# Edge stage of a graph layer: the first eight turns read their rows from memory in order, ScalarE clears half of the sums, TensorE multiplies the identity

### What is the reference?

```python
h = (x @ W.T).reshape(n, H, D)
h_src, h_dst = h[src], h[dst]
alpha = einsum('ehd,hd->eh', h_src, a_src) + einsum('ehd,hd->eh', h_dst, a_dst)
enc = relu(edge_attr @ edge_W.T + edge_b).reshape(-1, H, D)
alpha = alpha + sum(enc * h_dst, axis=-1)
alpha = where(alpha >= 0, alpha, 0.2 * alpha)
ex = exp(alpha - segment_max(alpha, dst)[dst])
attn = ex / maximum(segment_sum(ex, dst)[dst], 1e-10)
out = segment_sum(h_src * attn[..., None], dst)      # by target node
```

### What does the change do?

Turns 0 to 7 are all loaded from `pre_rows`; the other 116 loaded turns are spread over the remaining 444. Before, turns 3 and 7 were the loaded ones of the first eight. The number of loaded turns and of gathers stays as it was. The loads use 11 semaphores in turn, not 6. Of the nine blocks of `sums` cleared in each of the first 11 turns, VectorE clears four and ScalarE five (by a copy of a zero). TensorE multiplies the identity by four copies of itself (128x512 float32) four times ahead of its first waits and once in each of the first 11 turns, into `ps_a`, which nobody reads before it is written anew.

```diff
@@ -1342,7 +1342,7 @@
 
 def pre_before(dims, d):
 
-    return d * dims["NP"] // dims["D"]
+    return min(d, KW) + max(0, d - KW) * (dims["NP"] - KW) // (dims["D"] - KW)
 
 
 def is_pre(dims, d):
@@ -1352,7 +1352,9 @@
 
 def pre_turn(dims, q):
 
-    return -(-(q + 1) * dims["D"] // dims["NP"]) - 1
+    if q < KW:
+        return q
+    return KW - (-(q - KW + 1) * (dims["D"] - KW) // (dims["NP"] - KW)) - 1
 
 
 def lay_out(a):
@@ -1444,6 +1446,7 @@
     R = 15
     RL = 3
     RP = 2
+    NZ = -(-NJ // LAG)
     V, A, PE = nc.vector, nc.scalar, nc.tensor
     sums = keep["sums"]
     with ExitStack() as st:
@@ -1499,6 +1502,7 @@
 
         c_in = s.sem("c_in")
         cleared = s.sem("cleared")
+        zeroed = s.sem("zeroed")
         set_up = s.sem("set_up")
         turns_in = s.sem2("turns_in", 4)
         idx_in = s.sem2("idx_in", 3)
@@ -1509,7 +1513,7 @@
         feat_in = s.sem2("feat_in", RP)
         rel_in = s.sem2("rel_in", RP)
         rows_in = s.sem2("rows_in", R)
-        RQ = 6
+        RQ = 11
         kept_in = s.sem2("kept_in", RQ)
         enc_done = s.sem("enc_done")
         enc_made = s.sem("enc_made")
@@ -1630,6 +1634,12 @@
 
             @block.tensor
             def _(pe):
+                def keep_busy(times):
+                    for m in range(times):
+                        PE.matmul(ps_a[:, 1, :].rearrange("p (b n) -> p b n", b=4), keep["ident"][:], keep["ident"][:].unsqueeze(1).to_broadcast([P, 4, P]),
+                                  start=True, stop=True, skip_group_check=True)
+
+                keep_busy(4)
                 pe.wait_ge(set_up, 1)
                 pe.wait_ge(c_in, 16 * 6)
 
@@ -1712,6 +1722,10 @@
                         pe.wait_ge(carry_made, w)
                         wait(pe, weighed, tau - LAG)
                         PE.matmul(ps_c, head_row[:], carry[:], start=True, stop=True).then_inc(carry_done, 1)
+                    if tau < LAG:
+                        keep_busy(1)
+                    if tau == LAG + 1:
+                        pe.wait_ge(zeroed, LAG)
                     if tau >= LAG + 1:
                         aggregate(tau - LAG - 1)
                     if k == 3 and 0 < w <= NW:
@@ -1785,9 +1799,14 @@
                     act.wait_ge(summed[0], d + 1)
                     A.copy(sums[:, bass.ds(j, 1), :].rearrange("p o w -> p (o w)"), ps_a[:, 0, 0:SRC_W]).then_inc(added, 1)
 
+                def clear(lo, hi):
+                    A.copy(sums[:, lo:hi, :], keep["iota_row"][:, 0:1].unsqueeze(2).to_broadcast([P, hi - lo, SRC_W])).then_inc(zeroed, 1)
+
                 rectify(0)
                 for tau in range(D + LAG + 1):
                     w, k = win(tau)
+                    if tau < LAG:
+                        clear(tau * NZ + NZ // 2, min(NJ, (tau + 1) * NZ))
                     if k == 0 and 0 < w <= NW:
                         leaked(w - 1)
                     if k == 3 and 0 < w <= NW:
@@ -1919,7 +1938,6 @@
                     V.tensor_tensor(v, v, by.unsqueeze(3).to_broadcast([P, TD, H, HD]), ALU.mult).then_inc(weighed, 1)
 
                 spreader(0)
-                NZ = -(-NJ // LAG)
                 for tau in range(D + LAG + 1):
                     w, k = win(tau)
                     if tau < D:
@@ -1929,9 +1947,10 @@
                     if tau + 1 < D:
                         spreader(tau + 1)
                     if tau < LAG:
-                        V.memset(sums[:, tau * NZ:min(NJ, (tau + 1) * NZ), :], 0.0).then_inc(cleared, 1)
+                        V.memset(sums[:, tau * NZ:tau * NZ + NZ // 2, :], 0.0).then_inc(cleared, 1)
                     if tau == LAG:
                         dve.wait_ge(cleared, 2 + LAG)
+                        dve.wait_ge(zeroed, LAG)
                     chain = k if 0 < w <= NW else KW
                     if chain == 1:
                         chain_runs(w - 1)
```

### What does the profiler show before the change?

How to read it: one execution, slowest core, us unless ns; L and a number is a source line. 1 busy time by engine, 2 the same in 40 slices (tenths; PEclk the granted TensorE clock), 3 DMA queues, 4 the chain that set the end, 5 groups by cost and what they waited for, 6 DMA issues and landing times. The chain is left out here.

```text
span 4978.1 us, 80367 instructions
## 1 busy us (share of the span) xinstructions
PE 4021.1 (81%) x22765; PEld 1889.2 (38%) x22765; DVE 2693.5 (54%) x5470; ACT 2294.1 (46%) x6074; POOL 1797.7 (36%) x1859
## 2 busy tenths in 40 slices
PE   5411798987687888888888788888876999999999
PEld 4200243322233333333333333333332666666666
DVE  7300696333566766666676667666765433333333
ACT  4200364554355555555555555555554433333333
POOL 3377101655544554554555555444541000000000
PEclk8655899999688888888888888888887699999999
DMA  7666102665555665555666565565653100000000
GB/s 212 178 216 202 40 2 73 204 204 179 158 163 164 173 172 165 169 164 165 170 174 168 165 168 170 165 169 164 173 162 98 60 2 7 8 7 7 7 7 7
DMA packets 378173, 629.74 MB, mean 127 GB/s; under 512 B 83912, under 2 KB 245063, under 8 KB 377536
## 3 DMA queue, kind: packets, MB, share of 16 engines
q1 hardware_dynamic: 277266, 356.80, 23.3%
q0 software_dynamic: 93408, 257.23, 19.3%
q10 hardware_dynamic: 7104, 11.01, 0.6%
HBM read 520.59 MB, written 104.12 MB: 125 GB/s over the span
## 5 line engine op out<-in xcount | busy, mean ns | idle before, releaser
L1628 POOL DMA_INDIRECT s_rows<-scratch_src_rows,s_idx_w x1312 | 1265.1, 964 | 1277.9 <-issue 515.2
L1836 DVE SCALAR_TENSOR_TENSOR s_enc<-s_enc,s_a_dst,s_ps_d 128x512 f32<-128x512 f32 x904 | 634.9, 741 | 268.3 <-DMA p_feats<-in_edge_f,p_tcol_i 127.0
L1691 PE MATMUL s_ps_a<-s_rows,s_hot_e 128*64 128x264 f32 x3616 | 638.2, 485 | 56.2 <-DVE s_rows L1919 36.3
L1733 ACT ACTIVATE s_enc<-s_ps_f 128x1024 f32<-128x1024 f32 x452 | 459.7, 1017 | 435.7 <-remote 194.4
L1919 DVE TENSOR_TENSOR s_rows<-s_rows,s_ps_x 128x1024 f32<-128x1024 f32 x452 | 545.7, 1207 | 9.8 <-ACT s_a_w L1764 6.9
L2284 DVE SCALAR_TENSOR_TENSOR kx_y_all<-e_ps_o,kx_gate,kx_y_all 128x256 f32 (+1 forms) x392 | 173.5, 480 | 684.6 <-PE e_ps_o L2339 684.6
L1687 PE MATMUL s_ps_a<-ke_sums,k_ident 128*128 x790 | 336.4, 513 | 206.6 <-DVE ke_sums L1912 95.1
L1912 DVE TENSOR_TENSOR ke_sums<-s_ps_a,ke_sums 128x264 f32 x509 | 218.4, 429 | 492.3 <-remote 246.9
L1778 ACT ACTIVATE s_hot_e<-k_iota_row,s_rel_w 128x64 f32<-128x64 f32 x1808 | 480.4, 338 | 0.0
L1668 PE MATMUL s_ps_s<-s_enc,s_head_sum 128*32 128x256 f32 x3616 | 348.4, 463 | 122.3 <-DVE s_enc L1836 100.8
L1786 ACT COPY ke_sums<-s_ps_a 128x264 f32 x395 | 148.9, 377 | 564.6 <-remote 299.1
(11 more groups left out here) (280 smaller groups left out, 5170.2 us busy)
## 6 DMA issues: line engine op xcount, KB each, us to landing
s_table<-scratch_dst_parts SPq DMA_DIRECT2D x904, 96.0 KB
s_rows<-scratch_pre_rows SPq DMA_DIRECT2D x124, 528.0 KB
s_relb<-scratch_rel_rows SPq DMA_DIRECT2D x226, 256.0 KB
scratch_pre_rows<-n_rows SPq DMA_DIRECT2D x62, 528.0 KB
scratch_pre_rows<-m_rows SPq DMA_DIRECT2D x62, 528.0 KB
s_rows<-scratch_src_rows,s_idx_w POOLq DMA_INDIRECT x1312
s_feat<-scratch_step_parts SPq DMA_DIRECT2D x226, 54.0 KB
s_pen_w<-scratch_pen_rows SPq DMA_DIRECT2D x228, 48.1 KB
```

Source lines behind the costliest of these rows:

```text
L1628: pool.indirect_dma_start(out=rows[:, d % R, m, :], out_offset=None, in_=scr["src_table"], in_offset=bass.IndirectOffsetOnAxis(ap=idx_w[:, ...
L1691: last = PE.matmul(ps_a[t * WN:(t + 1) * WN, sub, 0:SRC_W], hot_e[:, d % 3, 2 * sub + t, :], rows[:, d % R, 2 * sub + t, :], start=(sub == ...
L1733: A.activation(enc[:, d % 2], ps_f[:], ACT.Relu).then_inc(enc_made, 1)
L1836: V.scalar_tensor_tensor(out=enc[:, d % 2, c, :], in0=enc[:, d % 2, c, :], scalar=a_dst[:, c:c + 1], in1=ps_d[:, c, :], op0=ALU.add, op1=A ...
```

### How long did it take before?

| what | before |
|---|---|
| time, median of 3 (lowest to highest) | 4995.38 us (4986.43 to 5006.86) |
| profiled execution, time and span | 4979.88 us, 4978.1 us |
| mean granted TensorE clock | 0.854 |
| TensorE, VectorE, ScalarE, GpSimd busy | 81%, 54%, 46%, 36% of the span |
| gathers of the edge stage, issued by GpSimd | 1312, mean 964 ns |
| loads of 528 KB from `pre_rows` | 124 |
| edge stage, first and last target-row product | 1247.9 and 3774.8 us |

### Did it help?

Slower: a run takes 0.51% more time than it did.

The changed kernel takes 5024.84 us (median of 40 runs), the kernel before 5000.37 us (40 runs): a ratio of 1.0051, 95% interval 1.0037 to 1.0064. It is slower by half a per cent, where 4971 us was forecast. The profiled execution of the changed kernel has a span of 5020.0 us, that of before 4978.1 us; the gap of the two traces, 41.9 us, is larger than that of the medians, 24.5 us.

The account below looks back on a forecast made before the run. Transfers, with no engine full, were taken to bound the edge stage's first eleven turns, where the change acts. 4995 us less 24 from the fill, with nothing counted for the remaining turns, gave 4971 us, range 4950 to 4993.

Parts of the forecast that it names:

- The remaining turns have six gathered turns more among 444, spread thinly: I count nothing.: Turns behind the edge stage's first: six more gathered turns among 444 were counted as changing the time by nothing.
- The gain of the fill: Edge stage, turn 0 to turn 10: ten turns fall from 72.1 us to about 48, a gain of 24.
- The stall of turn 1: Fill, turn 1: it alone takes 25.1 of the 72.1 us of ten turns.
- the mean pace: Fill: with 24 gathers removed, the pace falls to some 4.5 to 5 us a turn.
- What holds turn 1: Turn 1: VectorE's 16.04 and 4.78 us idle put down to a DMA, probably instructions, behind the burst of gathers.
- Transfers as the limit of the fill: First eleven turns: no engine is full, transfers bound them; near 0.9 MB a turn at 234 GB/s is 3.8 us.
- The clears and the products: Fill: halved clear mostly hidden; TensorE, busy 6.31 of 10 us, has room for identity products, which may shorten the chain.
- Transfers hide most of it: Fill, each turn: halving the clear takes about 1.1 us of 2.04 off VectorE, but transfers hide most.
- The way to the other side: Fill: tables behind eight big loads, 6.9 us a turn; ten turns about 90, kernel 5013 us; slower by over 0.5%: 0.06.

### Why was the prediction wrong?

The forecast was 4971 us, 24 below the time before. The measured effect is 24.5 us the other way, a ratio of 1.0051 (1.0037 to 1.0064).

**The main cause.** While GpSimd issues gathers one right after the other (a row of gathers), TensorE's signals come late, mostly just behind the end of the row: in the mean 0.3 us after the end of an operation with no gather under way, 2.3 to 2.6 us in the third gather of a row, over 5 us in the fifth. VectorE waits for them with its products. The new choice of loaded turns makes two gathered turns follow each other without a pause more often: in the trace there are 20 rows of seven or more gathers behind turn 16, where the kernel before had 6. Beside them stand all 17 of its turns of over 8.4 us, where the kernel before had 5 such turns (the median turn takes 5.7 us), and what these turns take above 5.5 us each, 54.6 us more than before, covers what was lost behind turn 10 (49.3 us in the traces). With the new choice of loads alone the kernel took 1.0088 of the time before; with the whole change but the later loads left in their old places (the last six given up) it took 0.9990, and with the clears and the products of the identity alone 0.9996. So the places of the later loads made the loss. That it is the rows of gathers that cost is also seen, less cleanly, from breaking them: with all of the change and the third and fourth gather of each turn made to wait for the next aggregation it took 0.9699, while the same wait put on all four gathers, which leaves them in one row, took 1.0037.

**The step that failed: "The remaining turns have six gathered turns more among 444, spread thinly: I count nothing."** I looked at how many turns are gathered and not at which. The new spacing, one load in 3.83 turns, put 85 of the 116 later loads in turns that had none, and thereby joined gathered turns into rows. Of the two traces, turns 10 to 451 took 2454.8 and 2504.1 us: 49.3 us more, where I had counted nothing.

**The gain of the fill (turns 0 to 10), forecast as 24 us from 72.** The direction was right, the size was not. Ten turns took 62.5 us, a gain of 9.6. The stall of turn 1 went, as forecast: from the product of turn 0 to that of turn 1 it was 20.2 us before and 6.9 after. But the gathers of turns 8 to 10, now a row of twelve, held turn 5 for 9.39 us; the forecast had no such row. From turn 1 to turn 4 the mean pace was as forecast, 5.0 us a turn, of single turns of 8.2, 3.0 and 3.8 us. With the loads alone, and with the whole change but old places for the later loads, the fill took 56.0 and 56.3 us, against 77.7 us with clears and products alone, on the same chip: there a gain of nearly 22 us, near the 24. One trace of each is all there is.

**What holds turn 1.** In the kernel before, VectorE stood 16.04 and 4.78 us ahead of its two products of turn 1. I put that down to a transfer, probably of instructions, behind the burst of gathers. The burst was right, the transfer was not: TensorE's products for it stand in the trace before as

```profile
1256.69 1.04 PE L1655 MATMUL s_ps_d<-s_hot,s_table 128*128 128x256 bf16 x4
```

and their signals arrived at 1268.75 and 1274.35 us, 11.5 and 16.6 us behind the ends at 1257.3 and 1257.7, the second of them after the last gather of the burst had ended (1272.5).

**Transfers as the limit of the fill.** This holds for part of it at most. I took 3.8 us a turn from 234 GB/s; that rate was no ceiling, as 263 GB/s were reached while turns took 3.0 and 3.8 us. In the long stall the transfers were not short: in the ten microseconds in which VectorE did 1.29 us of work they moved 260 GB/s.

**The clears and the products.** "Transfers hide most of it" (of the clear's gain) came to the right size for another reason. VectorE's clear fell from 2.04 to 0.94 us and the clock in the fill rose, 0.99 from 1260 to 1270 us where it had been 0.50. Alone they took 0.9996 of the time before (0.9977 to 1.0016), and the fill without them took 56.0 us against 56.3 with them. VectorE and TensorE had time to spare there: in the stalls they waited for signals.

**The way to the other side** that I named, tables standing behind loads of 528 KB at 6.9 us and more a turn, is not what made the kernel slower: the fill gained. It had some part in one turn, turn 2, which took 8.2 us and in which TensorE waited 3.36 us for features that were issued behind such a load. The kernel did land on that side, by a way that I had not named.

**What stays open.** Why exactly these pairs of turns join into one row is not settled. In the changed kernel 19 of the 20 joined pairs, and in the kernel before all 6, stand right ahead of a loaded turn; but of the pairs that begin with a window's second turn and have a loaded turn on either side, none of 7 joined before and 4 of 5 after. So the places alone do not decide it; that timing feeds back is my guess. Nor does the number of long rows order the kernels: with the new choice of loads alone there were 12, and the time was 1.0088 of before. By which path a gather holds up TensorE's signal the traces do not tell, nor whether the signal is late or the result itself, as the ends of TensorE's operations are estimates. The Trainium skill, page "DMA: Bandwidth & Descriptors", section "SWDGE vs HWDGE vs iDMA", says that GpSimd's cores write the descriptors of such transfers one pair at a time into rings in SBUF, which the transfer engines drain; no run here shows that this is what the signals wait behind. The wait in the middle of a turn's gathers also does more than shorten rows: it moves gathers into loaded turns, so that three gathered turns and a loaded one have rows of 2, 4, 4 and 2 in place of 4, 4, 4 and none. I did not separate the evener load on GpSimd and the transfers from the signals themselves. For the signals speaks that those of the aggregation came sooner (0.96 us behind the operation, not 1.44).

### What carries over to other kernels?

A change in which turns use which source moves every later one too; count not only how many of a kind there are, but how long their longest row without a pause is. Where GpSimd gathers while other engines pass work to each other in short steps, look at the time between an operation's end and the start of what waits for it, in and out of the rows of gathers; if it grows inside them, try to break the rows before trying to shorten any engine's work (here one wait ahead of the third of four gathers, which also spread the gathers over the loaded turns, took 3% off the time before). And halved clears or added products in a stretch whose engines stand waiting were worth nothing here, though the clock rose.

### What did the runs show of the hardware?

- TensorE's signals are late during rows of gathers: 0.02 us in the median without one, 2.4 us in the third of a row, 11.5 and 16.6 us in the row of 24 at the start of the stage before, and 19 us in that row with clears and products alone. VectorE's and ScalarE's are not: 0.01 us in the median throughout. Other operations went on meanwhile: TensorE issued its next products, and gathers kept their 1.25 us.
- SyncE's issues go slower in such a row as well: in the kernel before, a pair of table loads took 1.46 us in the median with no gather under way and 2.7 us when begun in the third gather of a row; in the changed kernel one took 4.24.
- The idle time so made is put down in the views to "remote", or to a transfer of another stage's name (25.59 us "DMA p_feats", where TensorE's signals arrived within 0.1 us of the end of the wait).
- The granted clock was 0.99 from 1260 to 1270 us of the changed kernel, with TensorE busy 8.88 of 10 us, and 0.52 in the next ten, though every one of these turns has a product of the identity. It fell behind a pause of 1.35 us and ahead of the long wait: four products that took 0.61 us at 1266.68 took 1.04 at 1271.62. The products of the identity stand in the same order as the rest, and when TensorE waits they wait too.

```profile
1266.68 0.61 PE L1665 MATMUL s_ps_d<-s_hot,s_table 128*128 128x256 bf16 x4
...
1270.23 0.92 PE L1678 MATMUL s_ps_s<-s_enc,s_head_sum 128*32 128x256 f32 x8 [1.35 <-issue]
...
1271.62 1.04 PE L1665 MATMUL s_ps_d<-s_hot,s_table 128*128 128x256 bf16 x4
...
1282.40 1.08 PE L1678 MATMUL s_ps_s<-s_enc,s_head_sum 128*32 128x256 f32 x8 [5.82 <-DVE s_enc L1855]
```
